# Attention with expert-choice routing on one core: the last output stage by halves, routing and the last normalization rearranged

### What does this kernel compute?

```python
# attention part
x = x + layernorm(attn(layernorm(x)) @ Wout.T)
# expert part, xf = layernorm(x).reshape(8192, 256)
scores = (tanh(xf @ gate_w.T) + 1.0) * 0.5
vals, idx = top_k(scores.T, 1024)            # per expert
y = layernorm(xf[idx]) * gamma + beta
o = (gelu(y @ fc1.T + b1) @ fc2.T + b2) * vals
out = xf.at[idx].add(o)
x = x + layernorm(out)
```

### Which lines change?

The attention's last turn works on two halves of four sequences each, with the residual add on DVE instead of GpSimd. In routing, the scores are transposed beside the first threshold step and split into parts by GpSimd; slots count from 1, one scan gives slots and counts, and the tile number comes from adding and subtracting 1.5 x 2^23 instead of seven comparisons. The constants of the one-hots are made in routing's block. The first expert's entries are made by GpSimd, its list products start with the first quarter of the one-hots, and its gather and norm go in two pieces. In the last stage the eight loads are issued together into eight tiles; ScalarE applies the norm to all eight columns of a group, DVE only computes statistics and shifts, the root of a group is taken ahead of the application before it, and SyncE stores.

```diff
# attention: the last turn becomes finish(NW - 1)
-            turn(NW, True, False, False, False)
+            finish(NW - 1)
...
# ScalarE
...
+                for i in range(4):
+                    take_projected(p, i)
+                half_inv_std(1, 0)
+                half_inv_std(1, 1)
+                half_inv_std(2, 0)
+                half_inv_std(2, 1)
+                wait(act, "z_st", p * 16)
+                half_normed(0)
+                half_normed(1)
+                half_scores(0)
+                half_scores(1)
# VectorE
+                def half_moments(k, z):
+                    bs = range(4 * z, 4 * z + 4)
+                    for b in bs:
+                        last = nc.vector.bn_stats(stats[k][:, b, :], A[:, b, :])
+                    last.then_inc(s[f"st{k}"], 1)
+                    wait(dve, f"st{k}", 2 * p + 2 * z + 1)
+                    nc.vector.memset(blank[:], 0.0)
+                    for b in bs:
+                        last = nc.vector.bn_aggr(mv[k][:, b, :], stats[k][:, b, :])
+                    last.then_inc(s[f"st{k}"], 1)
+
+                def half_norm(k, z, dst, rdy):
+                    wait(dve, f"n{k}", 2 * p + 2 * z + 2)
+                    for b in range(4 * z, 4 * z + 4):
+                        last = ts(dst[:, b, :], A[:, b, :], mv[k][:, b, 0:1], rstd[k][:, b:b + 1], ALU.subtract, ALU.mult)
+                    last.then_inc(s[rdy], 1)
+
+                def half_residual(z):
+                    wait(dve, "ao", p + 1 + z)
+                    bs = slice(4 * z, 4 * z + 4)
+                    tt(A[:, bs], A[:, bs], X[:, bs], ALU.add).then_inc(s["x1_rdy"], 1)
+
+                sum_outputs(p, slice(CW - 1, CW))
+                wait(dve, "op_cp", p * 4 + 2)
+                half_moments(1, 0)
+                wait(dve, "op_cp", p * 4 + 4)
+                half_norm(1, 0, A, "ao")
+                half_moments(1, 1)
+                wait(dve, "xr_in", (p + 1) * 16 * PIECES)
+                half_residual(0)
+                wait(dve, "x1_rdy", p + 1)
+                half_moments(2, 0)
+                half_norm(1, 1, A, "ao")
+                wait(dve, "xf_st", p * 16 * PIECES)
+                wait(dve, "xt_ps", p * 4)
+                half_norm(2, 0, XF, "xf_rdy")
+                half_residual(1)
+                wait(dve, "x1_rdy", p + 2)
+                half_moments(2, 1)
+                half_norm(2, 1, XF, "xf_rdy")
# TensorE
+                for i in range(4):
+                    out_project(p, i)
+                for z in range(2):
+                    wait(pe, "xf_rdy", p + 1 + z)
+                    wait(pe, "m1_rdy", NW * CW)
+                    for k in range(KD):
+                        if z:
+                            wait(pe, "xt_sb", p * 4 + k + 1)
+                        four(ring(k), lambda t: XF[:, 4 * z + t, k * P:(k + 1) * P]).then_inc(s["xt_ps"], 1)
+                for z in range(2):
+                    wait(pe, "xt_sb", p * 4 + 2 * z + 2)
+                    for k in range(KD):
+                        last = mm(PP[0][0:E, z, :], wgate_sb[:, k, :], xfT[:, k, z * 512:(z + 1) * 512],
+                                  start=k == 0, stop=k == KD - 1)
+                    last.then_inc(s["sc_ps"], 1)
...
# routing: GpSimd
+            exact = dict(allow_small_or_imprecise_dtypes=True)
+            nc.gpsimd.iota(one_to_P[:], [[1, P]], base=1, channel_multiplier=0, **exact)
+            nc.gpsimd.iota(tiles_no[:], [[1, ST]], base=0, channel_multiplier=0, **exact)
+            nc.gpsimd.iota(tok[:, 0], [[1, NB]], base=0, channel_multiplier=0, **exact)
+            nc.gpsimd.iota(tok[:, 1], [[0, NB]], base=0, channel_multiplier=1, **exact).then_inc(s["const"], 1)
+            pool.wait_ge(s["tr_sb"], 1)
+            for k in range(3):
+                nc.gpsimd.tensor_copy(val_v[k], as_tiles(valT)).then_inc(s["part"], 1)
+                if k < 2:
+                    pool.wait_ge(s["part"], 2 * k + 1)
+                    nc.gpsimd.tensor_tensor(as_tiles(valT), as_tiles(valT), val_v[k], ALU.subtract).then_inc(s["part"], 1)
+                    pool.wait_ge(s["part"], 2 * k + 2)
+            pool.wait_ge(s["part"], 5)
+            pool.wait_ge(s["const"], 3)
# routing: ScalarE
+            act.wait_ge(s["tr_ps"], 1)
+            nc.scalar.activation(valT[:], pT[1][:], ACT.Copy).then_inc(s["tr_sb"], 1)
+            act.wait_ge(s["tr_ps"], 2)
+            nc.scalar.activation(slotT[:], pT[0][:], ACT.Copy).then_inc(s["tr_sb"], 1)
+            act.wait_ge(s["hi"], 3)
+            nc.scalar.activation(hi_v, as_tiles(hiT), ACT.Copy).then_inc(s["lo"], 1)
# routing: TensorE
                 mm(pC[:, 0:1], blkones[:], cnt[:], start=True, stop=True).then_inc(s["tot"], 1)
+                if i == 0:
+                    transposes(1, val)
...
+            pe.wait_ge(s["cs2"], 1)
+            mm(pS[:, 0:1], earlier[:], rnk[:, SL - 1:SL], start=True, stop=True).then_inc(s["off2"], 1)
+            pe.wait_ge(s["slot1"], 1)
+            transposes(0, msk)
# routing: VectorE
-            ts(rnk[:], rnk[:], off[:, 0:1], need[:], ALU.add, ALU.is_le).then_inc(s["rank"], 1)
-            dve.wait_ge(s["rank"], 1)
-            tt(msk[:], msk[:], rnk[:], ALU.mult).then_inc(s["ties"], 1)
+            stt(msk[:], rnk[:], need[:, 1:2], msk[:], ALU.is_le, ALU.mult).then_inc(s["ties"], 1)
             dve.wait_ge(s["ties"], 1)
+            dve.wait_ge(s["gt"], 1)
+            scan(rnk[:], gtm[:], msk[:], 0.0, ALU.add, ALU.add).then_inc(s["cs2"], 1)
             tt(gtm[:], gtm[:], msk[:], ALU.add).then_inc(s["sel"], 1)
+            dve.wait_ge(s["off2"], 1)
+            nc.vector.tensor_copy(off[:], pS[:, 0:1]).then_inc(s["need"], 1)
+            dve.wait_ge(s["need"], 3)
             dve.wait_ge(s["sel"], 1)
-            ts(msk[:], gtm[:], 1.0, None, ALU.mult, ALU.add, accum_out=cnt[:]).then_inc(s["slots"], 1)
-            nc.vector.tensor_tensor_scan(rnk[:], one[:], gtm[:], 0.0, ALU.mult, ALU.add).then_inc(s["cs2"], 1)
-            dve.wait_ge(s["off2"], 1)
-            nc.vector.tensor_copy(off[:, 1:2], pS[:, 0:1]).then_inc(s["need"], 1)
-            dve.wait_ge(s["need"], 3)
-            dve.wait_ge(s["cs2"], 1)
-
-            nc.vector.scalar_tensor_tensor(rnk[:], rnk[:], off[:, 1:2], gtm[:], ALU.add, ALU.mult).then_inc(s["slot1"], 1)
-            dve.wait_ge(s["slot1"], 1)
-            ts(rnk[:], rnk[:], -1.0, None, ALU.add).then_inc(s["slotm"], 1)
-
-            dve.wait_ge(s["tr_sb"], 1)
-            f = lambda t: t[:].rearrange("p q e g -> p (q e g)")
-            ts(f(hiT), f(slotT), float(P), None, ALU.is_ge).then_inc(s["hi"], 1)
-            for j in range(2, ST):
-                dve.wait_ge(s["hi"], j - 1)
-                nc.vector.scalar_tensor_tensor(f(hiT), f(slotT), float(P * j), f(hiT), ALU.is_ge, ALU.add).then_inc(s["hi"], 1)
-            dve.wait_ge(s["hi"], ST - 1)
-            by_block = lambda t: t.rearrange("p e (g q) -> p q e g", q=Q4)
-            for q in range(Q4):
-                nc.vector.scalar_tensor_tensor(by_block(lo_t[:, :, :, 0])[:, q], hiT[:, q], -float(P), slotT[:, q],
-                                               ALU.mult, ALU.add).then_inc(s["lo"], 1)
-                nc.vector.tensor_copy(by_block(hi_t[:])[:, q], hiT[:, q]).then_inc(s["lo"], 1)
-
+            stt(msk[:], rnk[:], off[:], gtm[:], ALU.add, ALU.mult).then_inc(s["slot1"], 1)
+
...
+            ts(hiT[:], slotT[:], -0.5 * P - 0.5, 1.0 / P, ALU.add, ALU.mult).then_inc(s["hi"], 1)
+            dve.wait_ge(s["hi"], 1)
+            ts(hiT[:], hiT[:], MAGIC, None, ALU.add).then_inc(s["hi"], 1)
+            dve.wait_ge(s["hi"], 2)
+            ts(hiT[:], hiT[:], -MAGIC, None, ALU.add).then_inc(s["hi"], 1)
+            dve.wait_ge(s["hi"], 3)
+            stt(lo_v, as_tiles(hiT), -float(P), as_tiles(slotT), ALU.mult, ALU.add).then_inc(s["lo"], 1)
...
# experts: the last stage's loads, all at once (SyncE)
-                if g >= NR:
-                    sp.wait_ge(s["f_n"], g - NR + 1)
-                    sp.wait_ge(s["f_na"], g - NR + 1)
-                sp.dma_start(acc[g % NR], a_v[g]).then_inc(s[f"a_in{g % NR}"], 16)
+                sp.dma_start(acc[g], a_v[g]).then_inc(s[f"a_in{g}"], 16)
+            for g in range(FT):
+                sp.wait_ge(s["f_rdy"], g + 1)
+                sp.dma_start(out_v[g], x1_sb[:, g]).then_inc(s["f_out"], 16)
+            sp.wait_ge(s["f_out"], 16 * FT)
# experts: GpSimd
+            pool.wait_ge(s["hihot"], 1)
+            for k in range(LK):
+                last = nc.gpsimd.tensor_tensor(entry[:, :, k, :], hihot[:],
+                                               entry_of(0, k).unsqueeze(2).to_broadcast([P, NB, ST]), ALU.mult)
+            last.then_inc(s["entry"], 1)
...
-                                            compute_op=ALU.bypass).then_inc(s[f"g_in{e % 2}"], 16)
+                                            compute_op=ALU.bypass
```

(128 more changed lines are left out.)

139 lines of the change are left out of this document (59 added, 80 removed).

### What does the profiler show before the change?

How to read it: one execution, slowest core, us unless ns; L and a number is a source line. 1 busy time by engine, 2 the same in 40 slices (tenths; PEclk the granted TensorE clock), 3 DMA queues, 4 the chain that set the end, 5 groups by cost and what they waited for, 6 DMA issues and landing times. The chain is left out here.

```text
span 2001.3 us, 80690 instructions
## 1 busy us (share of the span) xinstructions
PE 1531.1 (77%) x37666; PEld 1051.4 (53%) x37666; DVE 1152.4 (58%) x2691; ACT 609.4 (30%) x902; POOL 442.8 (22%) x390
## 2 busy tenths in 40 slices
PE   4777787887888878888787776722299999999940
PEld 2355565565565565565565455612166666666640
DVE  1674775865874775786684684447624344344147
ACT  1433234234234234344233231110123322223312
POOL 1110212212212212212212211110133343433136
PEclk9977868879877878879778877655599999999975
DMA  2120021121121111112111100151324444333156
GB/s 67 44 52 20 25 48 46 46 48 47 46 48 42 37 46 41 47 45 60 41 39 49 46 4 25 46 172 44 111 38 119 124 122 104 63 71 80 16 136 221
DMA packets 107570, 126.37 MB, mean 63 GB/s; under 512 B 23012, under 2 KB 98532, under 8 KB 107108
## 3 DMA queue, kind: packets, MB, share of 16 engines
q1 hardware_dynamic: 86628, 96.03, 16.2%
q0 software_dynamic: 12288, 16.79, 5.2%
q10 hardware_dynamic: 8320, 8.39, 1.3%
HBM read 86.32 MB, written 43.25 MB: 65 GB/s over the span
## 5 line engine op out<-in xcount | busy, mean ns | idle before, releaser
L1804 PE MATMUL e_pO<-w,hT 128*128 128x256 f32 x1024 | 224.3, 380 | 6.2 <-ACT hT L1622 6.2
L1793 PE MATMUL e_pH<-yT,w 128*128 128x512 f32 x512 | 222.9, 593 | 0.9 <-ACT yT L1609 0.9
L1804 PEld LDWEIGHTS e_pO<-w,hT 128*128 128x128 f32 x1024 | 193.4, 190 | 38.5 <-ACT hT L1622 12.8
L1723 DVE TENSOR_TENSOR O<-e_pO,b 128x256 f32<-128x256 f32 x64 | 27.1, 423 | 274.1 <-PE e_pO L1804 274.1
L367 POOL TENSOR_TENSOR GST<-ST_bd,eGC 128x256 f32<-128x256 f32 x128 | 79.9, 632 | 424.9 <-DVE ST_bd L710 424.9
L1583 POOL DMA_INDIRECT acc_scr<-O,idx x64 | 111.0, 1734 | 214.6 <-DVE O L1725 210.3
L1793 PEld LDWEIGHTS e_pH<-yT,w 128*128 128x128 f32 x512 | 96.6, 190 | 116.8 <-issue 115.3
L695 DVE SCALAR_TENSOR_TENSOR V2T<-chain,parmask,VT_bd 128x128 f32<-128x128 f32 x256 | 75.8, 337 | 138.1 <-PE chain L966 137.6
L1042 PE MATMUL pp<-xnT,w_sb 128*128 128x512 f32 x256 | 149.1, 724 | 6.7 <-DVE K_rows L723 4.3
L966 PE MATMUL chain<-M,V_bd 32*32 32x32 f32 x8192 | 117.3, 208 | 39.9 <-issue 39.9
L966 PE MATMUL chain<-MV,S_bd 32*32 32x32 f32 x8192 | 119.1, 210 | 27.2 <-issue 26.6
(11 more groups left out here) (194 smaller groups left out, 2644.0 us busy)
## 6 DMA issues: line engine op xcount, KB each, us to landing
X<-in_x SPq DMA_DIRECT2D x64, 256.0 KB, 3.2
R<-g_scr SPq DMA_DIRECT2D x16, 512.0 KB
RB<-g_scr SPq DMA_DIRECT2D x16, 512.0 KB
x_scr<-A SPq DMA_DIRECT2D x32, 256.0 KB, 2.4
xf_scr<-XF SPq DMA_DIRECT2D x32, 256.0 KB, 2.8
w<-in_fc1T SPq DMA_DIRECT2D x8, 1024.0 KB, 5.1
w<-in_fc2T SPq DMA_DIRECT2D x8, 1024.0 KB, 7.6
x_sb<-x_scr SPq DMA_DIRECT2D x8, 1024.0 KB, 12.9
```

The costliest lines, as they stand in the source:

```text
L1793: last = mm(pH[n % NPH][:], w1[i][:, k, c * P:(c + 1) * P], yT[i][:, k, z * 512:(z + 1) * 512], start=k == 0, stop=k == KD - 1)
L1804: last = mm(pO[n % 3][:, 0:D], hT[:, c, t * P:(t + 1) * P], w2[i][:, c, :], start=c == 0, stop=c == FC - 1)
```

### How long did it take before?

| what | value |
|---|---|
| median of the timed runs | 1996.89 us |
| the profiled execution's own time | 2003.14 us |
| its span in the trace | 2001.3 us |
| busy: PE, PEld, DVE, ACT, POOL | 1531.1, 1051.4, 1152.4, 609.4, 442.8 us |
| chain that ended last: PE, DVE, ACT, DMA | 24%, 3%, 1%, 1% of the span |
| HBM over the span | 65 GB/s |

### What was expected?

TensorE was taken to wait on three serial chains and to be the limit elsewhere; savings of 7 + 10 + 5.5 + 4 - 3 + 11 = 34.5 us gave 1962 us, between 1948 and 1979.

### Faster or slower?

Faster: a run takes 2.0% less time than it did.

The changed kernel takes 1958.67 us (median of 10 runs, 1945.46 to 1965.30) against 1998.84 us for the kernel before (10 runs, 1981.62 to 2005.00): ratio 0.9802, 95% interval 0.9771 to 0.9833. The forecast was 1962 us. The profiled execution took 1961.38 us, its span 1959.6 us.

What follows compares the result with a forecast made beforehand.

Steps and rivals of the forecast that it cites:

- allowance for sharing: First list and gather: GpSimd and DVE sharing work may cost 3 us of the gains there.
- Attention's last turn by halves: End of attention: statistics and norm start about 3.5 us earlier, scores stored near 1322 us instead of 1329.18; 7 us less.
- Routing's tail: Last threshold step to first one-hots: short rounding replaces tile-number steps, score parts leave the chain; 10 us less.
- Entries on GpSimd beside the one-hots: First list: GpSimd builds entries beside DVE's 8.90 us of one-hots, list products run between their pieces; about 5.5 us less.
- Gather and norm in two pieces: First expert's norm, which waited for all eight gathers, gives back 4 us when done by halves.
- The last stage: Last normalization: shifts computed ahead cut each group from 6.83 us to near 4.8; 11 us less after ACT's longer first group.
- Attention's other turns: The seven full attention turns, where TensorE is the limit, stay as they are; 0 us.
- The experts: The eight experts, where TensorE is the limit, stay as they are; 0 us.

### Why was the prediction right, and where one of its steps was not?

The main cause of the gain: the three serial chains in which TensorE waits (attention's end, routing to the first expert, the last normalization) became 32.7 us shorter, 13.5 us of it in the last normalization (71.8 to 58.3 us), 8.8 us in routing, 7.1 us in attention's last turn, 4.7 us in gather and norm, against 1.4 us lost in the first list. Measured were 1958.67 us against 1998.84 us; forecast 1962 us. That the total came so near is in part luck: the chains gave 1.8 us less than the 34.5 us forecast, two misses in them went opposite ways (the first list 3.9 us worse than forecast with its allowance for sharing, the last stage 2.5 us better), and some 9 us of the measured 40 us are in none of them.

- **Attention's last turn by halves, 7 us forecast, 7.1 measured.** With the old turn put back into the changed kernel, the way from the last projected copy to routing is 30.93 us again, against 23.80. Step and size are right.
- **Routing's tail, 10 us forecast, 9.9 measured.** From the last threshold step to the first one-hots it fell from 21.66 to 11.76 us, 9.9 less. Not foreseen was that the score parts on GpSimd lengthened the threshold steps by 0.9 us: a DVE operation with two tensor inputs waited for GpSimd, 0.69 and 0.90 us in place of 0.16.
- **Entries on GpSimd beside the one-hots, 5.5 us forecast, with 3 us set aside for sharing: this step failed.** The list took 1.4 us longer, so sharing cost about 7 us where 3 were set aside. DVE's one-hots grew from 8.90 to 11.47 us, and GpSimd needed 13.24 us for five products that DVE does in 3.2. The two engines took turns: GpSimd's products took 3.1 us each beside a one-hot and 1.05 us once DVE was through. So the entries ended the stretch, and all 2.3 us of list products came after them, where the forecast had them hidden. With the entries on DVE the one-hots take 8.89 us, and the list is 3.0 us shorter than in the changed kernel and 1.6 us shorter than before the change.
- **Gather and norm in two pieces, 4 us forecast, 4.7 measured** (23.76 to 19.11 us).
- **The last stage, 11 us forecast, 13.5 measured; the size was a little low and the reason half right.** The forecast said that DVE's small shift waits for GpSimd's add and that this sets the pace of 6.83 us. The wait is real, but the shift is only the first operation to meet the add. With the shift alone made immune, the wait moved to the four wide norm operations behind it, from 1.37 to 1.53 - 2.51 us, and the stage lost 4.8 us. With the shift made exposed again in the new stage it was drawn out from 0.13 to 1.35 us (median) and the stage stayed at 57.8 us, because it is done before ScalarE wants it. With the new loads and the roots ahead, but half of the norm on DVE, the stage was at 66.85 us. So 8.5 of the 13.5 us are gone when the norm is shared again, and with the whole norm on ScalarE the floor is ScalarE's own 4.56 us and the add's 4.50 us a group; the forecast's 4.8 us was 0.24 us too high. Loads together and roots ahead make 0.2 us (67.0 against 66.85 us) while the norm is shared; what they are worth with the whole norm on ScalarE was not tried.
- **Attention's other turns, 0 forecast, 10.6 us less between the two traces; the cause stays open.** No instruction changed there. Timed against itself the old kernel has ratio 0.9998 (0.9970 to 1.0026), but its own two traces reach the same instruction at 1301.20 and 1283.80 us, so the difference between two single traces need not come from the change. The medians point the other way: 40.2 us were gained where everything behind the turns accounts for 31.1, and the interval's nearer end is 33.4 us (1998.84 x 0.0167). The new last stage alone gained 21.1 us for 9.0, all but attention's new last turn 35.9 us for 23.6, and routing, list and gather alone 17.0 us for 10.3. The excess is 7 to 12 us each time; in the first three of these four kernels the smaller figure lies outside the interval of the gain, in the last it lies inside. So some microseconds in the unchanged turns seem to belong to the changed programs. What in them does it (where tiles or code lie, for instance) was not tried.
- **The experts, 0 forecast, 1.6 us more; the cause stays open.** The first 32 products took 15.62 us, not 14.00: in the first 3.5 us the granted clock was 0.53, where in the trace before it was 1.00 from the first product. It is not the earlier start: with only the last stage changed, or only its shift, and all ahead of the experts as before, the same 32 products took 15.92 and 16.46 us. Both traces of the unchanged kernel have 14.00 us, all eight traces of altered ones 15.62 to 17.05 us.

On the waits the Trainium skill says, in "SBUF — State Buffer", section "Who interferes with whom", that a DVE instruction with two SBUF inputs contends with a GpSimd instruction that reads SBUF, and that whichever issues first blocks the other fully. These traces agree: the threshold addition, the row one-hots and the whole shift, all with two SBUF inputs, were drawn out, GpSimd's products and DVE's one-hots went one after the other, and the shift by columns, with one tensor input and one element, kept 1.03 us for eight beside a running add. The same section says that a tensor-scalar operation can enter a mode that takes the shared ports too; the wide norm operations, 2.51 us for 1.37, fit it.

### What carries over to other kernels?

When a DVE operation is seen to end together with a GpSimd one, curing that operation only hands the wait to the next exposed one: list all that DVE does in the group, and move to ScalarE, or ahead of its use, whatever can meet GpSimd. Work given to GpSimd to run beside DVE is priced as if the two took turns, here 13.2 us until the entries were done beside 8.9 us of one-hots, unless DVE's operations are known not to meet it. Before a difference in an untouched stretch is explained, look at how far the same kernel's traces differ there: here 17 us in 1300. Then compare medians: a gain in them that exceeds the changed stretches, again and again, is not explained by that spread.

### What did the runs show of the hardware?

- Unchanged instructions do not take the same time: seven turns of attention ended between 1277.21 and 1301.20 us over the traces. The granted clock goes along with this in part: over the first 1275 us its mean was 0.82 for the earliest, but 0.80 for one that ended at 1295.84, and 0.81 in both traces of the unchanged kernel, which ended at 1283.80 and 1301.20. So the mean clock does not tell all.
- The granted clock over the first 100 us was 0.95 in six traces and 0.93 in four. The Trainium skill, "TensorE: Matmul & The Clock Gate", section "What's actually happening", says that the slow phase at a kernel's start varies from run to run; the traces agree.
- A GpSimd add of 128 x 2048 float32 takes 4.50 us with DVE's statistics running beside it; the same add in attention's turns, where wide DVE operations with two tensor inputs fell into it (1.22 and 2.28 us in one such turn), took 7.64 us. In the last stage a shift of 128x8 and the first column of the norm, a row of 256, were drawn out to the add's end; in routing a one-element addition of 0.16 us took 0.90 us beside a GpSimd subtraction of 1.28 us and ended with it.
- Eight shifts of one column cost DVE 1.03 us where one of eight columns costs 0.13 us. The larger number is the better one only if the 0.13 us would wait on the path.
